# Moving the output projection behind the first half of the weighted sum in one step out of four

## The chip, the cores and the metric

The kernel runs on one core of one Trainium2 chip. The metric is the device time of one execution in microseconds; the time given is a median of three runs.

## What is computed

A layer with cross-attention (each query keeps its 32 largest of 1601 scores) and a mixture of experts behind it. Cut to what matters here:

```python
x: (16, 512, 256)   ctx: (16, 1601, 256)      # 16 batches, 512 queries each, all f32
q = layernorm(x) @ Wq.T + bq ; k = ctx @ Wk.T + bk ; v = ctx @ Wv.T + bv
scores = q @ k.T / 16
attn = softmax(scores, kept only at the 32 largest of each row, -inf elsewhere)
x = x + (attn @ v) @ Wo.T + bo
y = layernorm(x)
shared = silu(y @ Sg) * (y @ Su) @ Sd
p, i = top_k(softmax(y @ Wr), 2)              # 16 experts, two for each token
x = x + shared + sum_k p_k * expert[i_k](y)
```

## The kernel before

**Stages.** The first 1130 us or so are the attention part, with routing of the tokens to experts beside it; then come the expert products and the shared feed-forward part. The change touches the attention part alone.

**Tiles and steps.** The queries are cut into 64 tiles of 128, four to a batch. `step(t, b, j, par)` is one step of a software pipeline: `t` is the tile (0 to 63, and a few more to drain), `b` the batch, `j` the tile's place in its batch (0 to 3). In step `t` the engines work on different tiles:

- TensorE computes the scores of tile `t` (128 x 1601, eight products), turns the probabilities of tile `t - 2` in four groups (`turn_prob`, L1276), takes the weighted sum of the values for tile `t - 2` in two halves (`weigh(0, ...)` and `weigh(1, ...)`, L1282, 13 chunks each), and projects tile `t - 3` (`product(outP, ...)`, the projection of this text; the matmuls carry the line of the helper, L1192).
- ScalarE copies the scores to SBUF (L731, L734), copies each turned group (`copy_probT`, L757), takes the exponentials of tile `t - 1` (L774, L765, L768), and copies the finished weighted sum to `attT` (L802).
- VectorE finds the 32 largest scores of tile `t`: four passes that find eight (L993, L1010) and replacements between them (L1004, L1015, and L967 for the last of the tile before), each over 1601 columns. Between them it does short work; at place `i == 4` (after the third pass that finds) it adds the projection of tile `t - 3` to the residual (`residual`, L920), at places 5 and 6 the statistics of the row.
- GpSimd subtracts the exponentials of what was not chosen (L569), which leaves the probabilities that TensorE turns, and does work of the routing and of the norms.

**Steps differ.** At `j == 0` TensorE also turns the normed rows for routing and makes the logits, at `j == 2` it turns the normed queries of the next batch, and at `j == 3` it computes the next batch's queries (`query`) and turns its memory (`turn_mem`), mixed with the second half of the weighted sum; ScalarE copies these too.

**Order and waits.** Each engine runs its own list in the order written, and semaphores tie them. TensorE's list is written out for all steps. VectorE, ScalarE and GpSimd have the steps of batches 4 to 13 in a hardware loop whose body is two batches (`walk`). The waits around the change: the turns wait for GpSimd (`s_masked`), the projection for ScalarE's `attT` (`s_att`) and, since it overwrites `outP`, for VectorE's residual of the step before (`s_res`); each group of the weighted sum waits for ScalarE's copy of that group (`s_turnread`); VectorE's residual waits for the projection (`s_proj`), and so does ScalarE's `attT` copy at the step's end. There are two PSUM banks for turned groups, used in turn.

Of the kernel before, what the change touches and what calls it, by code (L numbers as in the profile page):

```python
# [39 lines left out]
def since(v, first):  # L40

    return not isinstance(v, int) or v >= first


def live(v, lag, n):

    return not isinstance(v, int) or 0 <= v - lag < n


def xattn_moe_kernel(nc, x, ctx_1024, Wq, bq, Wk, bk, Wv, bv, Wo, bo, Wr, Wg, Wu, Wd, Sg, Su, Sd, out):  # L50
    B, T, D = x.shape
# [3 lines left out]
    DC = D // P  # L55
    FC = FS // P
    NT = B * T // P
# [39 lines left out]
    def rows(c):  # L97
        return P if c < SF else SR
# [4 lines left out]
    with ExitStack() as ctx:  # L103
        def sb(name, shape, dt=F32):
            return ctx.enter_context(nc.sbuf_tensor(name, shape, dt))

        def psum(name, shape, dt=F32):
            return ctx.enter_context(nc.psum_tensor(name, shape, dt))

        def sem(name):  # L110
            return ctx.enter_context(nc.semaphore(name))
# [17 lines left out]
        attT = sb("attT", [P, DC, P])  # L129
# [25 lines left out]
        Cvo = sb("Cvo", [P, DC, D])  # L155
# [38 lines left out]
        outP = psum("outP", [P, 512])  # L194
# [78 lines left out]
        s_att = sem("attT_copied")  # L273
        s_proj = sem("proj_done")
        s_rsum = sem("rsum_ready")
        s_res = sem("residual_added")
# [903 lines left out]
        def _(pe):  # L1180
# [9 lines left out]
            def product(to, terms):  # L1190
                for n, (lhsT, rhs) in enumerate(terms):
                    mm = pe.matmul(to, lhsT, rhs, start=(n == 0), stop=(n == len(terms) - 1))  # L1192
                return mm
# [24 lines left out]
            def give(after=None):  # L1218


                n = turn.next()
                if after is not None:
                    pe.wait_ge(s_turnread, after)
                elif not isinstance(n, int) or n > 2:
                    pe.wait_ge(s_turnread, turn.now(2))
                return turnP[(turn.n - 1) % 2]

            def turn_mem(b, q, i):

                h, g = i % DC, GROUPS[i // DC]  # L1230
                if i == 0:
                    pe.wait_ge(s_mem[q], (b - q) * 16 + 32)
                to = give()
                for n, c in enumerate(g):
                    mm = pe.transpose(to[:, n * P:n * P + rows(c)], mem[0:rows(c), q, c, h * P:(h + 1) * P],  # L1235
                                      ident[0:rows(c), 0:rows(c)])
                mm.then_inc(s_turn, 1)

            def turn_rows(src, c):
                to = give()  # L1240
                for n in range(TPB):
                    mm = pe.transpose(to[:, n * P:(n + 1) * P], src(n, c), ident[:])
                mm.then_inc(s_turn, 1)

            def query(c):

                product(give()[:], [(Aqk[:, k, c * P:(c + 1) * P], xnT[:, k, :]) for k in range(DC)]).then_inc(s_turn, 1)
# [13 lines left out]
            def step(t, b, j, par):  # L1261
                if live(t, 0, NT):

                    if since(t, 1):
                        pe.wait_ge(s_score, t * 2)
                    for n, (a, z) in enumerate(CHUNKS):
                        if j == 0:

                            pe.wait_ge(s_turnread, turn.now(DC * (NG - 1 - n)))
                        mm = product(scoreP[:, 512 * n:512 * n + z - a], [(qT[:, k, j * P:(j + 1) * P], memT[:, par, k, a:z]) for k in range(DC)])  # L1270
                        if z in (HALF, SP):
                            mm.then_inc(s_scored, 1)
                def turn_prob(g):
                    to = give()
                    for n, c in enumerate(g):
                        mm = pe.transpose(to[0:rows(c), n * P:(n + 1) * P], prob[:, c * P:c * P + rows(c)], ident[:])  # L1276
                    mm.then_inc(s_turn, 1)
                    return turn.now()

                def weigh(h, chunks, mq):  # L1280
                    for c in chunks:
                        mm = pe.matmul(pvP[:, h * P:(h + 1) * P], mem[0:rows(c), mq, c, h * P:(h + 1) * P],  # L1282
                                       probT[0:rows(c), c, :], start=(c == 0), stop=(c == SC - 1))
                    return mm

                def xn2_part(n, c):
                    return xn2[:, par, n, c * P:(c + 1) * P]

                marks = {}

                def beside(i):


                    if j == 0 and live(b, 2, B):
                        if i == 0:
                            pe.wait_ge(s_xn2, b * TPB - TPB)
                        if i < DC:
                            turn_rows(xn2_part, i)
                            marks["xn2T"] = turn.now()
                        if i == 2:  # L1300

                            if isinstance(b, int) and b == 2 or not isinstance(b, int):
                                for c in range(DC):
                                    pe.wait_ge(s_scat[c], 16)
                            to = give(marks["xn2T"])
                            for n in range(TPB):
                                mm = product(to[:, n * E:(n + 1) * E],
                                             [(xn2T[:, k, n * P:(n + 1) * P], Wr_sb[:, k, :]) for k in range(DC)])
                            mm.then_inc(s_turn, 1)
                    if j == 2 and i in (1, 2) and live(b, -1, B):  # L1310
                        if i == 1:
                            pe.wait_ge(s_xn, b * TPB + 2 * TPB)
                        turn_rows(xn_part, i - 1)
                copied = []
                if live(t, 2, NT):

                    pe.wait_ge(s_masked, t * 2 - 3)
                    copied = [turn_prob(g) for g in GROUPS[:2]]
                if live(t, 3, NT):
                    pe.wait_ge(s_att, t - 2)  # L1320
                    if since(t, 4):
                        pe.wait_ge(s_res, t - 3)
                    product(outP[:, 0:D], [(attT[:, k, :], Cvo[:, k, :]) for k in range(DC)]).then_inc(s_proj, 1)
                if live(t, 2, NT):
                    mq = par if j >= 2 else (par + 1) % 2
                    if since(t, 3):
                        pe.wait_ge(s_att, t - 2)
                for i, g in enumerate(GROUPS):
                    if live(t, 2, NT):
                        pe.wait_ge(s_turnread, copied[i])  # L1330
                        weigh(0, g, mq)
                        if i + 2 < NG:

                            if i == 0:
                                pe.wait_ge(s_masked, t * 2 - 2)
                            copied.append(turn_prob(GROUPS[i + 2]))
                    beside(i)
                done = 0
                if j == 3 and live(b, -1, B):
                    for i in range(DC):  # L1340
                        query(i)
                        for m in MEM_BEHIND[i]:
                            turn_mem(b + 1, (par + 1) % 2, m)
                            if done < SC - 2:
                                weigh(1, range(done, done + 2), mq)
                                done += 2
                if live(t, 2, NT):
                    weigh(1, range(done, SC), mq).then_inc(s_pv, 1)
                if j == 2 and live(b, 2, B):

                    pe.wait_ge(s_chosen, b - 1)
                    pe.wait_ge(s_cum, b * 5 - 9 + TPB)
                    product(give()[:, 0:TPB * E],
                            [(before[:], chosen[:].rearrange("p j e -> p (j e)")),
                             (ones[:], cum[:, 0:TPB, :].rearrange("p j e -> p (j e)"))]).then_inc(s_turn, 1)
                if isinstance(b, int) and b == B + 1 and j == 2:

                    pe.wait_ge(s_score, 2 * NT)
                    pe.wait_ge(s_cum, 5 * B - 4 + TPB)
                    product(scoreP[:, 0:E], [(ones[:], cum[:, TPB, :])]).then_inc(s_count, 1)  # L1360


            for t in range(NT + 2 * TPB):
                step(t, t // TPB, t % TPB, t // TPB % 2)
# [135 lines left out]
```

## Time and profile before

| what | value |
|---|---|
| median of three runs | 1613.21 us (1612.98 to 1614.73) |
| profiled execution, its own time | 1610.84 us |
| its span | 1609.1 us |
| TensorE busy | 1496.9 us, 93% |
| VectorE busy | 1299.2 us, 81% |
| ScalarE busy | 842.4 us, 52% |
| GpSimd busy | 716.5 us, 45% |
| mean granted TensorE clock | 0.975 |

The span runs from the first instruction to the last. Engines overlap, so the shares don't add up to one. In the rows, PE is TensorE, PEld its weight loads, DVE VectorE, ACT ScalarE, POOL GpSimd; L and a number is a line of the kernel. A matmul of the program on f32 data shows as several matmuls in the trace.

### The profile page before, as it was taken

Reading aid. Unit: us, or ns where it says so; the run is one execution under the profiler, and the core shown is the slowest. Engines: PE = TensorE matmul, PEld = TensorE weight load, DVE = VectorE, ACT = ScalarE, POOL = GpSimd, SP = SyncE. Lnnn points to the kernel's source line nnn. Section 1 sums busy time; section 2 is a strip of 40 time slices with the busy share of each in tenths; the row PEclk is TensorE's granted clock in tenths of the full one; section 3 lists DMA queues with packets and bytes.
Section 4 is the critical chain, followed back from the end, with each engine's and each line's share of the span. In section 5 each row is a group of like instructions: output and inputs, shape, how many; then the busy total and the mean of one; then the engine's idle time right before and its main releaser. Section 6 shows DMA issues by size and latency. Waiting matters only on the chain.

```text
span 1609.1 us, 30329 instructions
## 1 busy us (share of the span) xinstructions
PE 1496.9 (93%) x8549; PEld 1161.0 (72%) x8550; DVE 1299.2 (81%) x2247; ACT 842.4 (52%) x1609; POOL 716.5 (45%) x930
## 2 busy tenths in 40 slices
PE   6799999999999999999999999986499999989997
PEld 4477877878777787777877778776377777756664
DVE  0999999999999999999999999993444444458877
ACT  3456666665656666666656666653155555521111
POOL 3234354655546555565555655545400000047775
PEclk9899999999999999999999999997699999999999
DMA  5001102012020120211202112024554444334444
GB/s 167 1 1 54 55 14 68 28 55 82 14 68 28 54 81 14 68 38 44 81 14 68 54 31 64 19 61 128 160 159 144 145 145 150 124 91 134 145 134 147
DMA packets 111584, 126.02 MB, mean 78 GB/s; under 512 B 10296, under 2 KB 103279, under 8 KB 111471
## 3 DMA queue, kind: packets, MB, share of 16 engines
q1 hardware_dynamic: 77230, 71.08, 14.5%
q0 software_dynamic: 12352, 33.59, 6.8%
q10 hardware_dynamic: 21888, 19.93, 3.7%
q8 instruction: 61, 1.00, 0.3%
q14 instruction: 53, 0.43, 0.1%
HBM read 78.42 MB, written 46.14 MB: 77 GB/s over the span
## 4 chain that ended last, share of the span: by engine, by line
PE 50%; issue 27%; DVE 18%; POOL 2%; ACT 2%; DVEq 1%; DMA 1%; SPq 0%; ACTq 0%; POOLq 0%
PE scoreP L1192 22%; PE pvP L1282 7%; PE outP L1192 5%; DVE work L1004 5%; PE pvP L1192 4%; PE turnP L1192 4%; DVE work L1015 3%; DVE best L1010 3%; DVE work L967 3%; PE turnP L1235 2%; PE turnP L1410 2%; PE turnP L1276 1%; POOL expert_in L560 1%; PE scoreP L1423 1%; PE turnP L1439 1%
## 5 line engine op out<-in xcount | busy, mean ns | idle before, releaser
L1282 PE MATMUL pvP<-probT,mem 128*128 128x128 f32 (+1 forms) x3328 | 427.0, 276 | 0.0
L1282 PEld LDWEIGHTS pvP<-probT,mem 128*128 128x128 f32 (+1 forms) x3328 | 404.9, 193 | 3.8 <-ACT probT L757 0.2
L1192 PE MATMUL scoreP<-memT,qT 128*128 128x512 f32 (+1 forms) x1024 | 356.0, 500 | 1.7 <-ACT work L734 1.7
L1010 DVE MAX8 best<-work 128x8 f32<-128x1601 f32 x192 | 349.8, 1822 | 9.4 <-DVE work L1004 3.0
L569 POOL TENSOR_TENSOR work<-work 128x1024 f32<-128x1024 f32 (+1 forms) x128 | 220.5, 1744 | 218.0 <-ACT work L768 216.4
L1192 PEld LDWEIGHTS scoreP<-memT,qT 128*128 128x128 f32 x1024 | 188.5, 189 | 146.7 <-issue 123.1
L643 POOL DMA_INDIRECT work<-expert_out,gidx x128 | 126.4, 987 | 327.9 <-issue 308.5
L1015 DVE MATCH_REPLACE8 work<-best,work 128x1601 f32<-128x1601 f32 x128 | 231.8, 1811 | 0.4 <-issue 0.4
L757 ACT ACTIVATE probT<-turnP 128x512 f32<-128x512 f32 (+1 forms) x256 | 124.8, 515 | 142.9 <-PE turnP L1276 142.8
L1091 DVE SCALAR_TENSOR_TENSOR xnT<-xnT,scoreP 128x128 f32<-128x128 f32 x144 | 41.4, 288 | 141.9 <-ACT xnT L824 141.9
L993 DVE MAX8 best<-work 128x8 f32<-128x1601 f32 x64 | 115.9, 1811 | 47.8 <-ACT work L734 47.6
L560 POOL DMA_INDIRECT expert_in<-xn,slot_i x128 | 129.4, 1011 | 45.4 <-issue 31.7
L1276 PE MATMUL turnP<-ident,work 128*128 128x128 f32 (+1 forms) x832 | 123.7, 275 | 17.1 <-POOL work L569 17.1
L731 ACT ACTIVATE work<-scoreP,rowc 128x1024 f32<-128x1024 f32 x64 | 71.3, 1115 | 124.7 <-PE scoreP L1192 120.1
L1276 PEld LDWEIGHTS turnP<-ident,work 128*128 128x128 f32 (+1 forms) x832 | 99.7, 142 | 27.7 <-POOL work L569 18.0
L1004 DVE MATCH_REPLACE8 work<-best,work 128x1601 f32<-128x1601 f32 x64 | 115.9, 1811 | 0.0
L967 DVE MATCH_REPLACE8 work<-best,work 128x1601 f32<-128x1601 f32 x64 | 115.9, 1811 | 0.0
L1192 PE MATMUL scoreP<-mem,Sgu_sb 128*128 128x512 f32 x256 | 112.8, 593 | 0.8 <-ACT mem L854 0.8
L768 ACT ACTIVATE work<-work,negmax 128x1601 f32<-128x1601 f32 x64 | 103.7, 1620 | 10.9 <-DVE work L967 10.8
L774 ACT ACTIVATE work<-work,negmax 128x1601 f32<-128x1601 f32 x64 | 104.2, 1627 | 5.0 <-ACT logit L745 1.9
L1192 PE MATMUL scoreP<-work,qT 128*128 x288 | 88.5, 390 | 8.2 <-issue 6.2
L824 ACT ACTIVATE xnT<-scoreP 128x128 f32<-128x128 f32 x144 | 40.0, 278 | 92.4 <-PE scoreP L1192 92.4
(169 smaller groups left out, 2282.6 us busy)
## 6 DMA issues: line engine op xcount, KB each, us to landing
mem<-in_ctx_dram SPq DMA_DIRECT2D x16, 1536.0 KB
mem<-expert_in SPq DMA_DIRECT2D x144, 128.0 KB, 2.0
expert_out<-work ACTq DMA_DIRECT2D x144, 128.0 KB, 1.7
res<-in_x_dram SPq DMA_DIRECT2D x16, 512.0 KB, 7.1
out_dram<-res SPq DMA_DIRECT2D x15, 512.0 KB, 3.2
expert_in<-xn,slot_i POOLq DMA_INDIRECT x128, 2.4
memT<-in_L_ffn_Wd_dram SPq DMA_DIRECT2D x2, 1024.0 KB, 8.2
work<-expert_out,gidx POOLq DMA_INDIRECT x128, 2.8
```

Source lines behind the costliest of these rows:

```text
L560: nc.gpsimd.indirect_dma_start(out=expert_in[:, :], out_offset=bass.IndirectOffsetOnAxis(ap=slot_i[:, q, n, k:k + 1], axis=0), in_=xn2[:, ...
L569: nc.gpsimd.tensor_tensor(prob[:, a:z], prob[:, a:z], rest[:, j % 2, a:z], ALU.subtract).then_inc(s_masked, 1)
L643: nc.gpsimd.indirect_dma_start(out=gath[:, h * TPB + r, k, :], out_offset=None, in_=expert_out[:, :], in_offset=bass.IndirectOffsetOnAxis( ...
L757: nc.scalar.activation(probT[0:r, g[0]:g[-1] + 1, :], src[0:r, 0:len(g) * P].rearrange("p (c n) -> p c n", n=P), ACT.Copy).then_inc(s_turn ...
L967: nc.vector.match_replace(rest[:, q, :], best[:, q, 8 * ROUNDS - 8:8 * ROUNDS], rest[:, q, :], GONE).then_inc(s_last, 1)
L993: nc.vector.max(best[:, q, 0:8], score[:, q, :]).then_inc(s_topk, 1)
L1004: nc.vector.match_replace(rest[:, q, :], best[:, q, 0:8], score[:, q, :], GONE).then_inc(s_topk, 1)
L1010: nc.vector.max(b8, rest[:, q, :]).then_inc(s_topk, 1)
L1015: nc.vector.match_replace(rest[:, q, :], b8, rest[:, q, :], GONE).then_inc(s_topk, 1)
L1192: mm = pe.matmul(to, lhsT, rhs, start=(n == 0), stop=(n == len(terms) - 1))
L1276: mm = pe.transpose(to[0:rows(c), n * P:(n + 1) * P], prob[:, c * P:c * P + rows(c)], ident[:])
L1282: mm = pe.matmul(pvP[:, h * P:(h + 1) * P], mem[0:rows(c), mq, c, h * P:(h + 1) * P], probT[0:rows(c), c, :], start=(c == 0), stop=(c == S ...
```

## The change

In the steps with `j == 3` the projection, with its two waits, stands behind the loop over the four groups (the first half of the weighted sum and the turns of the third and fourth group) and ahead of the next batch's query product. In the steps with `j` 0, 1 and 2 it stays where it was.

```diff
-                if live(t, 3, NT):
-                    pe.wait_ge(s_att, t - 2)
-                    if since(t, 4):
-                        pe.wait_ge(s_res, t - 3)
-                    product(outP[:, 0:D], [(attT[:, k, :], Cvo[:, k, :]) for k in range(DC)]).then_inc(s_proj, 1)
+                def project():
+                    if live(t, 3, NT):
+                        pe.wait_ge(s_att, t - 2)
+                        if since(t, 4):
+                            pe.wait_ge(s_res, t - 3)
+                        product(outP[:, 0:D], [(attT[:, k, :], Cvo[:, k, :]) for k in range(DC)]).then_inc(s_proj, 1)
+                if j != 3:
+                    project()
                 if live(t, 2, NT):
                     mq = par if j >= 2 else (par + 1) % 2
                     if since(t, 3):
...
                                 pe.wait_ge(s_masked, t * 2 - 2)
                             copied.append(turn_prob(GROUPS[i + 2]))
                     beside(i)
+                if j == 3:
+                    project()
                 done = 0
                 if j == 3 and live(b, -1, B):
                     for i in range(DC):
```

## Rows read from the trace of the kernel before

**Rows 1.** The page: busy us, share of the span, instructions of each engine.
```profile
PE 1496.9 (93%) x8549; PEld 1161.0 (72%) x8550; DVE 1299.2 (81%) x2247; ACT 842.4 (52%) x1609; POOL 716.5 (45%) x930
```

**Rows 2.** Busy time by stretch: one batch, and the first step with a weighted sum.
```profile
core 0: us, PE busy (x) PEld busy (x) DVE busy (x) ACT busy (x) POOL busy (x), PEclk, DMA share, GB/s
499.00:565.00 66.00, 64.92 (x412) 52.18 (x411) 64.13 (x92) 41.40 (x70) 36.52 (x49) 1.00 0.16 50
...
63.50:68.00 4.50, 4.38 (x20) 4.15 (x21) 3.84 (x5) 2.43 (x4) 3.76 (x3) 0.50 0.00 0
```

**Rows 3.** Waits: engine, line, for whom, us in total, times, longest.
```profile
DVE best L993 <- ACT work L734: 47.6, 15, 28.6
...
PE outP L1192 <- DVE res L920: 19.6, 21, 3.0
```

**Rows 4.** Timeline of TensorE: the projection at j = 3, batches 1 and 14.
```profile
147.35 1.10 PE L1192 MATMUL outP<-Cvo,attT 128*128 128x256 f32 x4 [1.10 <-DVE res L920]
...
1008.21 1.10 PE L1192 MATMUL outP<-Cvo,attT 128*128 128x256 f32 x4 [0.85 <-DVE res L920]
```

**Rows 5.** Timeline of VectorE and ScalarE, starts of j = 0 (batches 6, 8, 9).
```profile
433.00 1.83 DVE L993 MAX8 best<-work 128x8 f32<-128x1601 f32 x1 [1.90 <-ACT work L734]
...
564.10 0.75 ACT L734 ACTIVATE work<-scoreP,rowc 128x578 f32<-128x578 f32 x1 [0.67 <-PE scoreP L1192]
...
565.61 1.83 DVE L993 MAX8 best<-work 128x8 f32<-128x1601 f32 x1 [1.74 <-ACT work L734]
...
630.70 0.74 ACT L734 ACTIVATE work<-scoreP,rowc 128x578 f32<-128x578 f32 x1 [0.67 <-PE scoreP L1192]
...
631.62 1.83 DVE L993 MAX8 best<-work 128x8 f32<-128x1601 f32 x1 [1.15 <-ACT work L734]
```

**Rows 6.** Timeline of a step with j = 1 (batch 7).
```profile
527.55 1.04 PE L1276 MATMUL turnP<-ident,work 128*128 128x128 f32 x8
...
528.39 1.08 ACT L757 ACTIVATE probT<-turnP 128x512 f32<-128x512 f32 x2
528.42 1.03 PE L1192 MATMUL outP<-Cvo,attT 128*128 128x256 f32 x4
529.28 1.05 PE L1282 MATMUL pvP<-probT,mem 128*128 128x128 f32 x8
```

**Rows 7.** Timeline of the step with j = 3 of the same batch.
```profile
542.34 1.04 PE L1276 MATMUL turnP<-ident,work 128*128 128x128 f32 x8
...
543.18 1.08 ACT L757 ACTIVATE probT<-turnP 128x512 f32<-128x512 f32 x2
543.62 0.47 DVE L920 SCALAR_TENSOR_TENSOR res<-outP,rsum,res 128x256 f32 x1
...
544.23 1.10 PE L1192 MATMUL outP<-Cvo,attT 128*128 128x256 f32 x4 [0.86 <-DVE res L920]
545.17 1.05 PE L1282 MATMUL pvP<-probT,mem 128*128 128x128 f32 x8
```

**Rows 8.** Timeline of step 2, which has no projection.
```profile
64.77 0.60 ACT L757 ACTIVATE probT<-turnP 128x512 f32<-128x512 f32 x1
...
65.42 2.08 PE L1282 MATMUL pvP<-probT,mem 128*128 128x128 f32 x8
```

**Rows 9.** Timeline, later in the j = 3 step of batch 7.
```profile
554.29 0.68 ACT L691 ACTIVATE qT<-turnP,a_bias 128x512 f32<-128x512 f32 x1
...
555.02 0.42 PEld L1235 LDWEIGHTS turnP<-ident,mem 128*128 128x128 f32 x4 [0.23 <-ACT qT L691]
```

**Rows 10.** Timeline around that step: GpSimd's difference, VectorE's replacement and residual, ScalarE's exponential.
```profile
537.90 3.16 POOL L569 TENSOR_TENSOR work<-work 128x1024 f32<-128x1024 f32 x2 [2.16 <-ACT work L768]
...
549.71 1.81 DVE L967 MATCH_REPLACE8 work<-best,work 128x1601 f32<-128x1601 f32 x1
...
552.77 1.62 ACT L768 ACTIVATE work<-work,negmax 128x1601 f32<-128x1601 f32 x1
...
559.30 0.47 DVE L920 SCALAR_TENSOR_TENSOR res<-outP,rsum,res 128x256 f32 x1
```

**Rows 11.** Timeline of TensorE, j = 3 of batch 0.
```profile
92.90 0.66 PE L1235 MATMUL turnP<-ident,mem 128*128 128x128 f32 x4 [1.77 <-ACT qT L691]
```

**Rows 12.** Timeline of TensorE, the projection at j = 2 (batches 6 and 8).
```profile
462.18 1.10 PE L1192 MATMUL outP<-Cvo,attT 128*128 128x256 f32 x4 [0.35 <-DVE res L920]
...
594.80 1.10 PE L1192 MATMUL outP<-Cvo,attT 128*128 128x256 f32 x4 [0.20 <-DVE res L920]
```

## The prediction

> **What bounds the kernel now.** I read the engine totals first, then the busy time and granted clock by stretch, the list of waits, and last the timeline of single steps. TensorE is busy 93% of the span and VectorE 81% [rows 1]. In one batch of the attention part (66 us) TensorE is busy 64.92 us and VectorE 64.13, at full granted clock [rows 2]. So neither engine has much to give, and what counts is who waits for whom. In this part TensorE's waits with a name are few: the costliest is for VectorE's residual addition in front of the projection, 19.6 us over 21 places [rows 3]. Fourteen of these 21 stand in the last step (j = 3) of batches 1 to 14; they run from 0.79 to 1.10 us and sum to 12.78; the first and the last are in [rows 4]. VectorE in turn waits at its first pass of j = 0, once per batch, for ScalarE's copy of the new scores [rows 3, 5]. Those two waits make a circle: scores of j = 0 start VectorE, VectorE runs four steps of top-k nearly without a gap and is behind by j = 3, TensorE waits for its residual, and only then goes on to the next batch's scores.
>
> **What the wait costs.** In an undisturbed step (j = 1) the eight turns start at 527.55, the projection at 528.42 and the weighted sum at 529.28: 0.87 + 0.86 = 1.73 us from turns to weighted sum [rows 6]. In the j = 3 step of the same batch the same stretch is 542.34 to 545.17, 2.83 us [rows 7]. The loss is 1.10 us, of which 0.86 is the wait named and 0.24 starting again. Over batches 1 to 14 that is 12.78 + 14 x 0.24 = 16.14 us.
>
> **The change part by part.** No instruction is added or removed: two products (four matmuls in the trace, 0.86 us) and their waits move behind the first half of the weighted sum, in j = 3 only. They issue no DMA and pass no DMA queue.
>
> *Removed.* At its new place the projection comes some 4 us later than the turns' end, about 547.3 in the batch shown; the residual it needs was ready at 543.62 + 0.47 = 544.09 [rows 7]. This wait goes, all 16.14 us.
>
> *Uncovered.* The first group of the weighted sum needs ScalarE's copy of the first turned group. ScalarE starts the pair of copies at 543.18, which is 0.84 after the turns begin, because it is still copying scores; 1.08 us for two [rows 7], and one alone takes 0.60 (the same copy in an early step [rows 8]: 64.77 to 65.37, with the matmul at 65.42). So the first copy ends 1.44 after the turns' start. Today the projection's 0.86 us stand just there, and the copy is ready before the 1.73 of an undisturbed step. With the projection gone, TensorE would be ready at 0.87 and must wait. From the end of ScalarE's write to the first matmul released I find 0.05 us twice (554.97 to 555.02 [rows 9], 65.37 to 65.42 [rows 8]); after VectorE it is 544.09 to 544.23, 0.14 [rows 7]. Restarting costs some 0.05 to 0.08 more in the first group (outP to pvP is 0.94 after the wait against 0.86). I take 1.44 + 0.05 + 0.07 = 1.56, so a new loss of 0.69 us per batch; the bounds are 1.44 + 0.05 - 0.87 = 0.62 and 1.44 + 0.14 + 0.08 - 0.87 = 0.79. Times 14: 9.66 us (8.7 to 11.1). An ordinary batch gains 1.10 - 0.69 = 0.41.
>
> *Nothing, and why.* The second copy ends at 544.26, and the second group would need it about 545.2. The softmax difference of GpSimd, which the turns wait for, ends at 537.90 + 3.16 = 541.06, 1.28 before the turns [rows 10]; its place relative to the turns does not move. The result of the projection comes some 3 us later, but VectorE takes it only at 559.30 [rows 10]; if that cover of about 10 us were gone, VectorE would lose the whole shift. Behind the projection now queue the query product and the turns of the next batch; ScalarE follows them with its copies, and its exponentials in that step wait for VectorE's last replacement, which ends at 551.52 while ScalarE gets there at 552.77 [rows 10]. Being 0.4 us earlier leaves 0.8. Batch 0 has no wait for a residual in j = 3; what it loses (0.7) falls into ScalarE's later lateness of that step (TensorE idles 1.77 us there [rows 11]). In batch 15 what follows is paced by VectorE, so I count nothing.
>
> *What is late next.* Without VectorE as a limit the sum is 16.14 - 9.66 = 6.48 us. But VectorE runs its steps in a hardware loop of two batches. At 631.62 (inside the loop's body) it starts 0.18 after the score copy ends (630.70 + 0.74). At 565.61 it starts 0.76 after it (564.10 + 0.75), with the idle gap 1.74 instead of 1.15 [rows 5]. I read this gap as the cost of VectorE's own jump back, not as waiting for scores; there are four such gaps, 1.74 to 1.90. If scores come 0.41 earlier there, VectorE doesn't start earlier. Its lateness, 0.58 today, becomes about 0.99, and it hits the projection of j = 2, which is not moved: today, of batches 2 to 14, TensorE waits there in just these four, 0.20 to 0.35 [rows 12]; it will wait 0.41 more. So four batches give back 4 x 0.41 = 1.64 us, leaving 6.48 - 1.64 = **4.8 us**.
>
> The Trainium skill ("Runtime: NRT & Kernel Launch", Instruction fetch mechanics) says that a taken branch to code outside the window already fetched must fetch it before going on. By that rule the jump's gap is a fixed cost of VectorE and the sum is 4.8; were the gap mere waiting for scores, it would be 6.5. The rows just read (0.76 against 0.18) agree with the rule.
>
> In the ten other batches VectorE's idle at j = 0 shrinks from 1.15 to about 0.75, and is not used up.
>
> **Sum.** The profiled execution took 1610.84 us (span 1609.1), the median of three timed runs is 1613.21, 2.4 more; the difference is not in the steps changed, so I subtract the same amount: 1613.21 - 4.8 = 1608.4. Its own range: a new loss of 0.62 or 0.79 gives 5.5 or 3.8 with the four batches limited; without that limit and with 0.62, 7.4: 1605.8 to 1609.4.
>
> **Rivals.**
> *The first group doesn't wait.* If ScalarE's copy is no bound, each batch gains the full 1.10; the four loop batches still give 1.10 back: 16.1 - 4.4 = 11.7, 1601.5 us. Against it: the copy's end at 1.44 is a row, and in [rows 8], the one step without a projection, TensorE does wait for it. Chance 0.08.
> *VectorE is the bound anyway.* Then the gap of 1.15 us at j = 0 is not slack but a fixed cost in every batch, as at the loop's end, and the period stays 66.0: no change, 1613.2. For it: VectorE is busy 64.13 of 66. Against it: it starts a steady 0.18 after the copy. Partial forms belong here (a wait in the second or third group). Chance 0.21.
> *The clock falls (slower).* TensorE now waits inside the chain of small matmuls. In [rows 8] after a long idle the granted clock is 0.50 (1.2 GHz) [rows 2] and eight matmuls of the weighted sum take 2.08 us against 1.05, 0.13 more for each. From about three such matmuls per batch (0.41 / 0.13) the gain is gone; if all eight of the first group ran so, 14 x 1.03 - 4.8 = 9.6 more: 1622.8. Against it: a wait of 0.86 in this very place leaves the clock at 1.00 [rows 2]. With the remaining unnamed ways to lose: 0.09.
> *The change doesn't do what it says*, the projection still waiting at its new place: needs a residual 3 us later than any shown; under 0.01, counted with the second.
>
> **Chances and range.** Likeliest 0.62, full gain 0.08, nothing 0.21, slower 0.09. About 0.2% (3.2 us) is what a measurement of this kernel can tell from no change; the likeliest case lies beyond it by 0.6 us at its weak end. Faster 0.70, same 0.21, slower 0.09. The range leaves out the full gain below and the slower case above: 1604.8 to 1613.6, about a microsecond of run-to-run scatter included (the three runs lie 1.75 apart).
>
> **What would show it.** In j = 3, turns to weighted sum 1.5 to 1.6 us instead of 2.83, released by ScalarE's copy (L757), with no wait on the residual (L920) in that step. A period of about 65.6 for ordinary batches. In j = 2 of batches 6, 8, 10 and 12, the wait for the residual at 0.6 to 0.8. VectorE's idle at j = 0 near 0.75, and near 1.8 at the loop's jumps. Wrong if the weighted sum starts at 0.87 (no wait), if VectorE's idle at j = 0 stays at 1.15 although TensorE is earlier, or if a new wait stands between the query product and the next scores.

## The result and the profile after

| | kernel before | changed kernel |
|---|---|---|
| median (lowest to highest), nine runs each on one chip | 1614.73 us (1612.98 to 1617.94) | 1609.92 us (1608.59 to 1612.62) |
| profiled execution, its own time; span | 1610.84; 1609.1 us | 1609.72; 1607.9 us |
| mean granted TensorE clock | 0.975 | 0.972 |

The ratio is 0.9972 (95% interval 0.9962 to 0.9982), about 4.5 us less. Forecast were 4.8 us less and 1608.4 us. The two medians lie 4.81 us apart, the two profiled executions only 1.12; the last section says where the difference went.

First the engine totals of the changed kernel and the kinds of work on the chain that ended last. The totals hardly differ from [rows 1], as no work was removed; of TensorE's 4.5 us more of busy time 2.9 lie in the expert stage, which ran at a lower clock (last section).

```profile
PE 1501.4 (93%) x8549; PEld 1166.7 (73%) x8550; DVE 1299.4 (81%) x2247; ACT 841.3 (52%) x1609; POOL 714.9 (44%) x930
...
PE 71%; issue 14%; DVE 9%; ACT 2%; POOL 2%; DMA 1%; DVEq 1%; SPq 0%; ACTq 0%; POOLq 0%
```

The same line of the kernel before:

```profile
PE 50%; issue 27%; DVE 18%; POOL 2%; ACT 2%; DVEq 1%; DMA 1%; SPq 0%; ACTq 0%; POOLq 0%
```

The chain now runs more through TensorE and half as much through VectorE. The waits of the changed kernel (columns as in [rows 3]) say how that came about:

```profile
DVE best L993 <- ACT work L734: 35.1, 11, 27.4
...
PE pvP L1282 <- ACT probT L757: 8.6, 16, 0.5
...
DVE best L993 <- issue: 7.0, 4, 1.9
...
PE outP L1192 <- DVE res L920: 6.3, 6, 2.3
```

TensorE's wait for the residual fell from 19.6 us in 21 places to 6.3 in 6, and a new one appeared: sixteen times 0.54 us for ScalarE's copy of the first turned group (L757), one for each j = 3 step. VectorE's four gaps at its loop's jump are now put down to "issue": it waits there for nothing that the profile shows.

The timeline of batch 7's j = 3 step after the change, to be laid beside [rows 7]:

```profile
538.89 1.03 PE L1276 MATMUL turnP<-ident,work 128*128 128x128 f32 x8
...
539.73 1.07 ACT L757 ACTIVATE probT<-turnP 128x512 f32<-128x512 f32 x2
540.16 0.47 DVE L920 SCALAR_TENSOR_TENSOR res<-outP,rsum,res 128x256 f32 x1
...
540.47 1.13 PE L1282 MATMUL pvP<-probT,mem 128*128 128x128 f32 x8 [0.54 <-ACT probT L757]
...
541.43 0.60 PE L1276 MATMUL turnP<-ident,work 128*128 128x128 f32 x4
...
543.99 1.03 PE L1192 MATMUL outP<-Cvo,attT 128*128 128x256 f32 x4
```

Turns to weighted sum take 1.58 us (540.47 - 538.89) instead of 2.83. The residual ends at 540.63, and the projection follows at 543.99 without a wait. The first group takes 0.96 us to the next turns (541.43 - 540.47), where the kernel before took 0.89 (545.17 to 546.06), so the restart costs 0.07.

The windows, the period and the waits one step earlier come next. First the batch's window (columns as in [rows 2]), then TensorE at j = 3 of batches 4, 5, 6 and 8, then its projection at j = 2 of batches 6 and 8 (see [rows 12]):

```profile
499.00:565.00 66.00, 65.25 (x415) 52.52 (x414) 63.31 (x93) 41.53 (x70) 36.90 (x50) 1.00 0.16 52
...
342.66 0.35 PE L1282 MATMUL pvP<-probT,mem 128*128 128x128 f32 x1 [0.54 <-ACT probT L757]
...
408.36 0.35 PE L1282 MATMUL pvP<-probT,mem 128*128 128x128 f32 x1 [0.54 <-ACT probT L757]
...
474.77 0.35 PE L1282 MATMUL pvP<-probT,mem 128*128 128x128 f32 x1 [0.54 <-ACT probT L757]
...
459.20 1.10 PE L1192 MATMUL outP<-Cvo,attT 128*128 128x256 f32 x4 [0.47 <-DVE res L920]
...
591.56 1.10 PE L1192 MATMUL outP<-Cvo,attT 128*128 128x256 f32 x4 [0.72 <-DVE res L920]
```

An ordinary batch takes 408.36 - 342.66 = 65.70 us; before it was 66.01, by the same matmul. A batch behind a jump takes 66.41 here. The waits at j = 2 grew from 0.35 and 0.20 to 0.47 and 0.72; the other two of the four are 0.46 and 0.45.

Last, VectorE's start of j = 0 in batches 8 and 9, beside [rows 5]:

```profile
560.34 0.74 ACT L734 ACTIVATE work<-scoreP,rowc 128x578 f32<-128x578 f32 x1 [0.67 <-PE scoreP L1192]
...
562.36 1.83 DVE L993 MAX8 best<-work 128x8 f32<-128x1601 f32 x1 [1.95 <-issue]
...
627.91 1.83 DVE L993 MAX8 best<-work 128x8 f32<-128x1601 f32 x1 [0.69 <-ACT work L734]
```

At the jump VectorE starts 1.28 us after the copy has ended (before: 0.76), elsewhere still 0.18 behind it (that copy began at 627.00). Its idle time in the ordinary batch shrank from 1.15 to 0.69.

**The yardstick used below.** Profiled executions differ by several microseconds in stages that the change doesn't touch. So each kernel is also measured from the start of ScalarE's copy (L734) at j = 0 of batch 1 to the same copy of batch 15: fourteen batches. Before, these are the two rows

```profile
101.99 0.75 ACT L734 ACTIVATE work<-scoreP,rowc 128x578 f32<-128x578 f32 x1 [0.78 <-PE scoreP L1192]
...
1028.08 0.74 ACT L734 ACTIVATE work<-scoreP,rowc 128x578 f32<-128x578 f32 x1 [0.78 <-PE scoreP L1192]
```

that is 926.09 us; after, 100.72 and 1022.57, or 921.85: 4.24 less, where the working had 6.48 - 1.64 = 4.84. Each value comes from one profiled execution; e6 and e10 below, which are one kernel, give 912.50 and 912.41. The same copy gives the length of each batch, from its j = 0 to the next one's (an ordinary batch is one of 2 to 14 without a jump; single ones differ from the value by up to 0.1, and batch 13 of e10 takes 65.33):

| batches | before | after | e4 | e5 | e10 |
|---|---|---|---|---|---|
| batch 1 | 65.23 | 64.66 | 64.67 | 65.87 | 65.87 |
| ordinary | 66.01 | 65.70 | 65.70 | 65.07 | 65.07 |
| the four with VectorE's jump in between | 66.75, 66.60, 66.65, 66.67 | 66.40, 66.66, 66.39, 66.38 | 65.91, 65.71, 65.70, 65.70 | 66.70, 66.57, 66.51, 66.51 | 65.44, 65.07, 65.07, 65.07 |

### The profile page after: what moved, and what is told of

Its sections match the earlier page's. It is cut to its first block, busy times and chain, and to the rows that moved or that the text cites. A ratio compares the mean times of both kernels' runs of the same rounds, so it can differ in the third digit from the quotient of the medians.

```text
span 1607.9 us, 30329 instructions
## 1 busy us (share of the span) xinstructions
PE 1501.4 (93%) x8549; PEld 1166.7 (73%) x8550; DVE 1299.4 (81%) x2247; ACT 841.3 (52%) x1609; POOL 714.9 (44%) x930
## 4 chain that ended last, share of the span: by engine, by line
PE 71%; issue 14%; DVE 9%; ACT 2%; POOL 2%; DMA 1%; DVEq 1%; SPq 0%; ACTq 0%; POOLq 0%
PE scoreP L1192 29%; PE pvP L1282 16%; PE outP L1192 6%; PE turnP L1192 4%; PE pvP L1192 4%; PE turnP L1276 3%; DVE work L1004 2%; PE turnP L1235 2%; PE turnP L1415 2%; DVE best L1010 2%; DVE work L1015 2%; PE turnP L1242 1%; POOL expert_in L560 1%; PE scoreP L1428 1%; DVE work L967 1%
## 5 line engine op out<-in xcount | busy, mean ns | idle before, releaser
L1192 PE MATMUL scoreP<-memT,qT 128*128 128x512 f32 (+1 forms) x1024 | 356.0, 500 | 1.7 <-ACT work L734 1.7
L1192 PEld LDWEIGHTS scoreP<-memT,qT 128*128 128x128 f32 x1024 | 188.8, 189 | 146.4 <-issue 122.9
L757 ACT ACTIVATE probT<-turnP 128x512 f32<-128x512 f32 (+1 forms) x256 | 124.8, 514 | 127.2 <-PE turnP L1276 127.2
L1192 PE MATMUL scoreP<-mem,Sgu_sb 128*128 128x512 f32 x256 | 112.8, 593 | 0.8 <-ACT mem L854 0.8
L1192 PE MATMUL scoreP<-work,qT 128*128 x288 | 89.5, 394 | 8.1 <-issue 6.1
```

Source lines behind the costliest of these rows:

```text
L757: nc.scalar.activation(probT[0:r, g[0]:g[-1] + 1, :], src[0:r, 0:len(g) * P].rearrange("p (c n) -> p c n", n=P), ACT.Copy).then_inc(s_turn ...
```

## The experiments

The theory: the residual's wait goes; in its place TensorE waits for ScalarE's copy, which the projection had covered; and VectorE's jump takes part of the rest back. The rivals: VectorE bounds every batch, a wait is only moved, or the gain comes from the order itself. One line for each kernel ahead of the details; "14 batches" is the yardstick, against 926.09:

| kernel | ratio (95%) | 14 batches, us |
|---|---|---|
| changed kernel | 0.9972 (0.9962 to 0.9982) | 921.85 (-4.2) |
| e1: behind in all steps | 1.0114 (1.0093 to 1.0135) | 949.41 (+23.3) |
| e2: the wait stays in front | 0.9995 (0.998 to 1.0009) | 925.08 (-1.0) |
| e3: a filler in the vacated place | 0.9971 (0.9957 to 0.9985) | 922.84 (-3.3) |
| e4: VectorE without its loop | 0.9952 (0.9933 to 0.997) | 919.06 (-7.0) |
| e5: before, residual early | 0.9939 (0.9921 to 0.9956) | 917.91 (-8.2) |
| e6: e5 without VectorE's loop | 0.9887 (0.9868 to 0.9906) | 912.50 (-13.6) |
| e7: changed, residual early | 0.9934 (0.9916 to 0.9953) | 920.47 (-5.6) |
| e8: behind in j = 2 and 3 | 1.0004 (0.999 to 1.0019) | 928.27 (+2.2) |
| e9: e7 without VectorE's loop | 0.9931 (0.9912 to 0.995) | 918.38 (-7.7) |
| e10: e6 again, beside e9 | 0.9874 (0.9856 to 0.9892) | 912.41 (-13.7) |

**e1: what the vacated place costs, where there is nothing to win.** The changed kernel, but the projection stands behind in every step.

```diff
-                if j != 3:
-                    project()
...
-                if j == 3:
-                    project()
+                project()
```

> The projection stands behind the first half of the weighted sum in all four steps. Theory (the projection covers ScalarE's copy of the first turned group; without it TensorE waits about 0.69 us; only j = 3 had a wait for the residual worth more): the three other steps lose 0.69 each, a batch takes 66.01 - 1.10 + 4 x 0.69 = 67.67 us, longer than VectorE's 64.9 (66.7 with the jump back), so nothing is given back at the loop's jumps; 14 batches are about 21 us slower than before, ratio 1.013. Rival (VectorE sets the period anyway): the ordinary steps hide most of it and the time stays within 3 us of before.

Measured: 1633.47 us, ratio 1.0114, which is 19.1 us more; over 14 batches 23.3 more. Its waits and the j = 3 step of two batches:

```profile
PE pvP L1282 <- ACT probT L757: 33.2, 62, 0.5
...
417.42 1.13 PE L1282 MATMUL pvP<-probT,mem 128*128 128x128 f32 x8 [0.54 <-ACT probT L757]
...
485.46 1.13 PE L1282 MATMUL pvP<-probT,mem 128*128 128x128 f32 x8 [0.54 <-ACT probT L757]
```

The same 0.54 us in 62 steps. The period is 68.04. With a cost of 0.78 a step (worked out below) four steps and the removed 1.10 give 66.01 - 1.10 + 4 x 0.78 = 68.03. So the place behind costs 0.78 in each step, and only in j = 3 does something larger go in exchange. With 0.69 the forecast had 21 us for the 14 batches. That the timed difference is smaller than 23.3 lies outside them: the expert stage (last section) took 255.9 us here, the shorter of its two lengths, and the granted clock over the span was 0.975 to 0.977 in the four runs against 0.969 to 0.974 in the kernel before beside them. That can account for some 2.6 of the 4.2 us; the rest is not traced.

**e2: is it the removed wait or the new order?** The product stands behind, but the wait for the residual stays in front.

```diff
                 if j != 3:
                     project()
+                elif live(t, 3, NT) and since(t, 4):
+                    pe.wait_ge(s_res, t - 3)
```

> As the changed kernel, but in j = 3 the wait for the residual stays in front of the weighted sum; only the product moves. Theory (all of the gain is the removed wait): weighted sum from 1.9 us after the turns, with the product's 0.86 behind it 2.8, against 2.83 before: no change against before (within 1 us), about 4.7 us slower than the changed kernel. Rival (the order of the products itself gives the gain): as the changed kernel, 4.5 us faster than before.

Measured: 0.9995, and 1.0 us less over 14 batches. Batch 7's j = 3:

```profile
545.83 1.03 PE L1276 MATMUL turnP<-ident,work 128*128 128x128 f32 x8
...
547.10 0.47 DVE L920 SCALAR_TENSOR_TENSOR res<-outP,rsum,res 128x256 f32 x1
...
547.62 1.16 PE L1282 MATMUL pvP<-probT,mem 128*128 128x128 f32 x8 [0.76 <-DVE res L920]
...
548.62 0.60 PE L1276 MATMUL turnP<-ident,work 128*128 128x128 f32 x4
```

The weighted sum starts 1.79 after the turns, its first group takes 1.00 instead of 0.89, and the projection's 0.86 comes later: 1.79 + 0.11 + 0.86 = 2.76, against 2.83 before. The order alone brings 0.07 a batch by these rows, 14 x 0.07 = 1.0 us. The other 3.2 of the 4.2 us are the wait's; the expectation had 4.7 for it, as it had for the whole change.

**e3: does work in the vacated place remove the new wait?** The changed kernel with a copy of the projection where it had stood; its result goes to an unused part of the weighted sum's bank and is never read.

```diff
                 if j != 3:
                     project()
+                elif live(t, 3, NT):
+                    pe.wait_ge(s_att, t - 2)
+                    product(pvP[:, D:2 * D], [(attT[:, k, :], Cvo[:, k, :]) for k in range(DC)])
```

> As the changed kernel, and in j = 3 a copy of the projection (same operands, result into unused columns, never read) stands in the vacated place, with no wait for the residual. It adds 0.86 us of matmuls per batch. Theory (TensorE idles there for ScalarE's copy): the weighted sum starts 1.73 after the turns instead of about 1.57, so a batch costs only 0.17 more than in the changed kernel, and with a fifth of that given back at the jumps the sum is 2 us slower than the changed kernel, 2.5 to 3 us faster than before. Rival (the idle there isn't real, or the copy isn't what releases): the full 0.86 shows, 14 x 0.86 = 12 us slower than the changed kernel less some 3 at the jumps, slower than before by 4.

Measured: 0.9971, 1.0 us slower than the changed kernel over 14 batches. Batch 7's j = 3:

```profile
544.94 1.04 PE L1276 MATMUL turnP<-ident,work 128*128 128x128 f32 x8
545.78 1.07 ACT L757 ACTIVATE probT<-turnP 128x512 f32<-128x512 f32 x2
545.81 1.03 PE L1192 MATMUL pvP<-Cvo,attT 128*128 128x256 f32 x4
546.68 1.05 PE L1282 MATMUL pvP<-probT,mem 128*128 128x128 f32 x8
```

Four matmuls more, 0.86 us of TensorE, cost 0.10 us a batch (period 65.80 against 65.70): they lie in the 0.78 us that the changed kernel idles away or loses restarting. No wait for the copy is left. Expected were 0.17 a batch and 2 us; the difference is again the mis-sized cost of the place, as 1.73 - (1.58 + 0.07) = 0.08 by these rows.

**e4: is the jump's gap VectorE's own?** The changed kernel, with VectorE's steps written out instead of looped.

```diff
-            walk(dve, step)
+            for t in range(NT + 2 * TPB):
+                step(t, t // TPB, t % TPB, t // TPB % 2)
```

> As the changed kernel, with VectorE's steps written out instead of in a hardware loop. Theory (VectorE's jump back costs 1.7 to 1.9 us at j = 0 of batches 6, 8, 10 and 12, and comes back as TensorE's wait for the residual in j = 2): VectorE starts 0.18 after the score copy in every batch, the waits of 0.45 to 0.72 in j = 2 go, 4 x 0.85 = 3.4 us faster than the changed kernel, 8 us faster than before. Rival (the gap at the jumps is waiting for scores that come late for another cause, ScalarE's or GpSimd's own jump): no change against the changed kernel.

Measured: 1606.33 us, 0.9952, which is 8.0 us less than before; 2.8 us less than the changed kernel over 14 batches, where 3.4 were expected. The same start of batch 8 (one line was added, so TensorE's L1192 is L1193 here):

```profile
559.67 0.74 ACT L734 ACTIVATE work<-scoreP,rowc 128x578 f32<-128x578 f32 x1 [0.67 <-PE scoreP L1193]
...
560.59 1.83 DVE L993 MAX8 best<-work 128x8 f32<-128x1601 f32 x1 [0.65 <-ACT work L734]
```

VectorE starts 0.18 after the copy, as in all batches but batch 6, and the four waits at j = 2 are gone. At batch 6 it still starts 0.53 behind the copy after 1.18 us of idle time, though VectorE has no loop there any more; that batch takes 65.91, and why is open. At the other three the gap was the jump's. The Trainium skill ("Runtime: NRT & Kernel Launch", Instruction fetch mechanics) says that a taken branch can stall on fetching its target and that kernels prefer full unrolling where possible; these rows agree, 1.28 us behind the copy with the loop and 0.18 without. That it is fetching, and not something else that the loop does at its jump, no run here shows.

**e5, e6: take the wait away at the other end.** The kernel before, with the projection in front everywhere. VectorE's residual and the two short operations after it come two places earlier in its step. e6 also has VectorE's steps written out, as in e4.

```diff
-                if i == 4:
+                if i == 2:
                     dve.wait_ge(s_rsum, t - 2)
...
-                if i == 5:
+                if i == 3:
                     dve.wait_ge(s_res, t - 2)
...
-                if i == 6:
+                if i == 4:
                     dve.wait_ge(s_ln2, t * 2 - 5)
```

> The kernel before, projection in front in all steps, but VectorE's residual and its two statistics stand two places earlier in every step (after the second pass that finds eight instead of the third). Theory (the price in j = 3 was VectorE's lateness alone, and the projection's place in front costs nothing because it covers ScalarE's copy): no wait for the residual is left in j = 2 or j = 3, ordinary batches take 64.9 to 65.0 us, now about VectorE's own 64.87; at the four jumps VectorE (66.6 to 66.8) sets the pace; about 10 us faster than before (8 to 12), more than twice the gain of the changed kernel. Rival (another wait stands right behind the one removed, such as the turns' wait for GpSimd with 1.3 us of slack): half of it, 5 us or less.

> As the kernel with the residual two places earlier, and VectorE's steps written out instead of a loop. Theory (what was left there is VectorE's jump back): every batch takes 65.0, 14 x 65.0 against 10 x 66.0 + 4 x 66.6, some 16 us faster than before, 5 to 6 faster than with the loop. Rival (VectorE's own work binds in all batches, jumps or not): 1 to 2 us faster than with the loop.

Measured: 1604.3 us, 0.9939, and 1597.61 us, 0.9887. Timed that is 10.6 and 17.3 us less than before (expected about 10 and 16), over 14 batches 8.2 and 13.6. Batch 7's j = 3 in e5, then VectorE at the end of batches 7 and 8:

```profile
536.08 0.45 DVE L920 SCALAR_TENSOR_TENSOR res<-outP,rsum,res 128x256 f32 x1
...
538.55 1.04 PE L1276 MATMUL turnP<-ident,work 128*128 128x128 f32 x8
...
539.42 1.03 PE L1192 MATMUL outP<-Cvo,attT 128*128 128x256 f32 x4
540.29 0.94 PE L1282 MATMUL pvP<-probT,mem 128*128 128x128 f32 x7
...
494.98 0.27 DVE L961 TENSOR_REDUCE slot<-onehot 128x128 f32 x1
...
560.04 0.27 DVE L961 TENSOR_REDUCE slot<-onehot 128x128 f32 x1
561.77 1.83 DVE L993 MAX8 best<-work 128x8 f32<-128x1601 f32 x1 [1.46 <-issue]
```

The residual is done 2.9 us ahead of the projection, and turns to weighted sum take 1.74 us with the projection between them. Now VectorE is the bound: 65.06 us from 494.98 to 560.04 with no gap longer than 0.15, and then 1.46 for the jump. In e6 and e10 that gap is gone at batches 8, 10 and 12, and 0.32 us of it are left at batch 6; nearly every batch of e10 takes 65.07 us.

**e7 and e9: the place behind, when there is no wait to escape.** e7 is the changed kernel with the residual early (e5's edit), e9 the same with VectorE's steps written out; e10 is e6 again, on e9's chip.

> The changed kernel (projection behind in j = 3) with the residual two places earlier. Nothing waits for the residual any more, so this measures what the place behind costs by itself. Theory (uncovered copy of ScalarE, 0.78 us by the trace of the changed kernel): ordinary batches take 65.7 against 64.95 with the projection in front, the two-batch bodies 131.5 in both; 6 to 7 us faster than before, 4 us slower than the kernel with the projection in front. Rival (with nothing to wait for, the place behind is as good): the same time as that kernel.

> The changed kernel (projection behind in j = 3) with the residual two places earlier and VectorE's steps written out. Neither the residual nor VectorE's jump can hide anything now, so it prices the place behind alone. Theory (0.78 us of uncovered copy per batch): a batch takes 65.7 against 65.08 with the projection in front (there VectorE's own pace binds), 14 x 0.62 = 8.7 us slower than that kernel within batches 1 to 14, about 9 us faster than before. Rival (the place behind costs nothing once no wait is left, as the equal times of the two kernels with VectorE's loop would say): the same time as that kernel, 17 us faster than before.

> The kernel of the run with the residual two places earlier and VectorE's steps written out, projection in front in all steps, once more beside the one above on the same chip: 16 to 18 us faster than before, as the first time; the distance to the run above is what the theory (8.7 us) and its rival (0) disagree on.

e9 took 1602.59 us, e10 1596.0: the place behind costs 6.6 us timed, and 918.38 - 912.41 = 5.97 over 14 batches. In e9 TensorE shows the known wait at j = 3:

```profile
409.34 1.13 PE L1283 MATMUL pvP<-probT,mem 128*128 128x128 f32 x8 [0.54 <-ACT probT L757]
...
475.04 1.13 PE L1283 MATMUL pvP<-probT,mem 128*128 128x128 f32 x8 [0.54 <-ACT probT L757]
```

Its period is 65.70, exactly the changed kernel's. So in an ordinary batch of the changed kernel no trace of the residual's wait is left, and what is left to pay is the place. VectorE bounds e10 at 65.07, so an ordinary batch loses 65.70 - 65.07 = 0.63 and not 0.78, as the forecast's 14 x 0.62 = 8.7 already had it. The 2.7 us that are missing lie in three batches. Batches 6 and 13 of e10 take 65.44 and 65.33, so that the place costs only 0.26 and 0.37 there. The rest is batch 1, which takes 65.87 in e10 and 64.22 in e9. A window of 3 us in it (columns as in [rows 2]), first e10, then e9:

```profile
157.50:160.50 3.00, 2.99 (x15) 2.99 (x16) 3.00 (x4) 1.35 (x3) 3.00 (x2) 0.54 0.00 0
```

```profile
157.50:160.50 3.00, 2.82 (x27) 2.63 (x25) 3.00 (x4) 2.12 (x5) 2.95 (x2) 1.00 0.00 0
```

In batch 1 TensorE waits late in j = 3 for ScalarE's copy of the queries (L691), 2.49 us in e10 and 1.71 in e9. In both this wait ends 55.1 us after the batch's start, so it hides what the place behind costs. Behind the longer wait TensorE ran at a granted clock of 0.54, close to the lower of its two levels (0.50, 1.2 GHz), and groups of four small matmuls took 1.06 us instead of 0.61; behind the shorter one it stayed at 1.00. From the wait's end to the product of the scores that is 5.15 against 3.49 us, the 1.65 us by which batch 1 is longer. e5 and e6 have the same long batch 1 (65.87 and 65.88), so their gains are net of it.

e7 missed its size: it was expected 4 us behind e5 and took the same time (1604.2 and 1604.3). Over 14 batches it is 2.6 us slower, less than 4 because its batch 1 is 1.64 shorter, as in e9; the expert stage gave the 2.6 back, with 255.5 us against e5's 258.4 (last section). The timed pair e5 and e7 alone would have said that the place costs nothing.

**e8: one more step behind.** The projection stands behind in j = 2 and j = 3 of the changed kernel (`if j < 2` in front, `if j >= 2` behind).

> The projection stands behind in j = 2 as well as in j = 3. Theory: in j = 2 only the four batches behind VectorE's jump have a wait for the residual (0.45 to 0.72 named, about 0.24 more to restart), the other ten would pay 0.78 for nothing; ordinary batches 66.5 us, the four 66.5 too; about 4 us slower than before, 8 us slower than the changed kernel. Rival (each step gains by the move as j = 3 does): faster than the changed kernel by 3 us or more.

Measured: 1.0004, and 2.2 us more over 14 batches:

```profile
467.78 1.13 PE L1282 MATMUL pvP<-probT,mem 128*128 128x128 f32 x8 [0.54 <-ACT probT L757]
483.35 1.13 PE L1282 MATMUL pvP<-probT,mem 128*128 128x128 f32 x8 [0.54 <-ACT probT L757]
...
534.25 1.13 PE L1282 MATMUL pvP<-probT,mem 128*128 128x128 f32 x8 [0.54 <-ACT probT L757]
```

The period is 66.48, which is 66.01 - 1.10 + 2 x 0.78 = 66.47. The 4 us expected missed in size, and the miss is batch 1. The nine ordinary batches lost as they should, 0.47 each. TensorE at 66.48 is slow enough to hide VectorE's jumps, as expected: all four batches with a jump take 66.47 or 66.48, 0.8 us less in sum than before. But batch 1 became 1.2 us shorter. Its projection at j = 2 waited too, in the kernel before:

```profile
131.66 1.10 PE L1192 MATMUL outP<-Cvo,attT 128*128 128x256 f32 x4 [1.89 <-DVE res L920]
```

The expectation counted waits at j = 2 in the four batches behind a jump alone and overlooked these 1.89 us; a later wait of 0.75 for L691 takes part of them back.

## Why the prediction held, and which term missed

- **The removed wait.** Right: none of the fourteen projections at j = 3 waits for the residual. e2 shows that this is where the gain is: with that wait left in front 1.0 of 4.2 us remain.
- **The uncovered copy.** Right in place and kind: all sixteen j = 3 steps wait for L757, 0.54 us. Turns to weighted sum were forecast at 1.56 and measured at 1.58. **The loss of 0.69 us per batch is the mis-sized term; it is 0.78.** The 1.56 was put together from the copy's end at 1.44, a release of 0.05 and a restart of 0.07. But the restart doesn't lie ahead of the weighted sum: it lengthens the first group (0.96 against 0.89). The release took the rest: one copy takes 0.60, so the first ends at 539.73 + 0.60 = 540.33, and the weighted sum starts 0.14 later; the 0.05 came from other releases ([rows 8, 9]). The loss is 1.58 + 0.07 - 0.87 = 0.78, just inside the stated bound of 0.79. The sums 66.01 - 1.10 + n x 0.78, for n = 1, 2 and 4 steps behind, give the measured periods of three kernels: 65.69 for the changed one (65.70), 66.47 for e8 (66.48), 68.03 for e1 (68.04).
- **The ordinary batch** therefore gained 1.10 - 0.78 = 0.32 by that sum, 0.31 by its length, instead of 0.41.
- **What VectorE gives back.** Right in mechanism, as e4 shows by removing the jump and with it these waits. TensorE's waits at j = 2 grew to 0.45 to 0.72 (forecast 0.6 to 0.8). Forecast were 1.64 us given back in four waits; they grew from 0.35, 0.20, 0.26 and 0.27 to 0.47, 0.72, 0.46 and 0.45, by 1.02 in sum. The growth is uneven (0.12 to 0.52) because the jump's gap is not quite fixed: 1.90 and 1.74 before at batches 6 and 8, 1.71 and 1.95 after. VectorE's start behind the copy went from 0.92 to 1.03 and from 0.76 to 1.28 there, by just as much as the two waits grew. Why the gap varies is open. With the two terms as measured the working's sum is 16.14 - 14 x 0.78 - 1.02 = 4.20 us, and the trace shows 4.24.
- **Where luck helped.** The two missed terms pulled opposite ways: the place cost 14 x 0.09 = 1.26 us more than forecast, and VectorE took 0.62 less back. Of the 4.8 us between the medians the changed batches explain 4.2; that the medians differ by the forecast number itself is chance.
- **The ordinary batch's slack.** Right in size: VectorE's idle time at j = 0 fell from 1.15 to 0.69 inside the loop (forecast 0.75), and to 0.75 to 0.92 in the batches ahead of it and behind it.
- **Batch 0.** Right: it waits for the copy at j = 3 as well, and its later wait for L691 shrank from 1.77 us [rows 11] to 0.95.

*The rivals.* That the first group would not wait is refuted by sixteen rows. That VectorE bounds every batch is refuted for this kernel (0.69 us of idle time are left, and the period moved), but it is true one step on: in e5 VectorE is the bound at 65.06. The clock did not fall at the new wait: 1.00 in the batch's window, and the eight matmuls of the first group took 1.13 us after the wait, against 1.05. Elsewhere it did fall, in batch 1 of e5, e6 and e10 (above) and at the end of the attention part of the changed kernel itself (last section), where the prediction counted nothing. That the wait moves with the projection: none was seen.

## What to carry to other kernels

Work that stands in front of a wait may be covering another engine's latency. Before it is moved, read what the slot covers: here 1.10 us of waiting were exchanged for 0.78, a net gain of 0.32. Where an engine waits for a late result, first see whether the result can come earlier; that kept the cover here and was worth 0.6% by itself (e5) against 0.3% for the change, and with VectorE's jump removed 1.1 to 1.3% (e6 and e10) against 0.5% (e4).

## What was not expected

**A hardware loop's jump on VectorE costs over a microsecond.** In e5, where VectorE waits for nothing else, its first pass behind a jump comes after 1.40 to 1.59 us of idle time, and in the changed kernel after 1.68 to 1.95. Removing the four jumps of the attention part brought 5.4 us in e6 against e5, over 14 batches.

**The expert stage, which no kernel here edits, takes two lengths.** From its first to its last turn of expert rows it took 255.9 us before and 258.5 after. The window of 1160 to 1400 us, first the kernel before, then the changed one:

```profile
1160.00:1400.00 240.00, 229.06 (x1201) 180.85 (x1200) 103.97 (x401) 127.06 (x400) 0.00 (x0) 0.99 0.48 147
```

```profile
1160.00:1400.00 240.00, 229.18 (x1185) 182.17 (x1183) 102.44 (x394) 125.00 (x395) 0.00 (x0) 0.96 0.47 146
```

The granted clock is 0.99 in the first and 0.96 in the second, and TensorE did 16 fewer matmuls there in as much busy time. The changed kernel's first stretch of lower clock stands behind two gaps at a jump of that stage's loop:

```profile
1187.84 0.69 PE L1192 MATMUL scoreP<-work,qT 128*128 x2 [1.03 <-DVE xnT L1094]
...
1189.66 0.41 PE L1415 MATMUL turnP<-ident,mem 128*128 128x128 f32 x2 [0.70 <-issue]
...
1190.96 1.06 PE L1192 MATMUL scoreP<-work,qT 128*128 x2
```

The pair took 1.06 us instead of 0.60, at a granted clock of 0.55 from 1190.9 to 1194.0 us, and the same pair at 1193.94 took 0.60 again. Apart from the start of the stage the changed kernel has five such stretches in it, the kernel before two. At this first place the kernel before has gaps just as long, 1.03 and 0.74 us, and stays at 1.00. What decides it stays open. It is not the kernel alone: the twelve runs of e2 go from 1608.99 us at a clock of 0.975 to 1619.11 at 0.970. But some kernels keep to one side, and that hides e7's loss: the granted clock over the span was 0.975 to 0.976 in all six runs of e7 and 0.969 to 0.973 in all six of e5.

**The end of the attention part lost 1.8 us.** From batch 15 to the first turn of expert rows the kernel before took 124.86 us and the changed one 126.70. The turns of the last step, first before, then after:

```profile
1103.62 1.09 PE L1276 MATMUL turnP<-ident,work 128*128 128x128 f32 x8 [2.75 <-POOL work L569]
```

```profile
1098.57 1.76 PE L1276 MATMUL turnP<-ident,work 128*128 128x128 f32 x7 [2.75 <-POOL work L569]
```

After the same wait of 2.75 us the granted clock is 1.00 in the first (1103.6 to 1105.4 us) and 0.54 in the second (1098.6 to 1101.8). Counted from batch 15's start, these turns begin 0.46 us later than before, and the residual behind them ends 1.9 later, as does all that follows. The same eight turns take 1.97 us in e2, e3, e4, e5 and e8 and 1.09 in e1 and e10. Whether the change brings this about in the changed kernel, or it falls so by chance, one profile of each does not show.

Together these make up the difference of the two profiled executions: the start-up ahead of batch 1 was 1.3 us shorter in the changed kernel (it goes from 100.2 to 106.8 us over all kernels), the fourteen batches 4.2 shorter, the end of the attention part 1.8 longer and the expert stage 2.6 longer, which gives 1.1 of the 1.2 us between the spans. The kernel before was profiled in one of its short executions: 1610.84 us is less than any of the 51 timed beside the experiments (1612.24 to 1619.55). So the gains of e5 and e6 are larger against those (10.6 and 17.3 us) than over the batches. Differences of a few microseconds are better read in the stage that was changed.
